# PSUM banks by a table, and a new order of the items on every engine, in a transformer tower on one core

## The edit

The rotation is replaced by a table with five fields for each product: name, index, count per sequence, which sequence it belongs to, and its bank. The product that `take` waits for is now the last one before it in the table with the same bank. The item lists of TensorE, VectorE, ScalarE and GpSimd are each put into another order. The instructions of an item, and the number of items, are as before. The diff, cut to its core:

```diff
@@ job table @@
-    jobs = [value(2), value(3), rotary(1, 0)] + turned[0] + [rotary(1, 1), sums[0]]
-    jobs += scores[0] + [gate(0), states[0]] + [("x2_t_ready", c, 2, BACK) for c in range(2)] + [rotary(1, 2), rotary(1, 3), outs[0], sums[1]]
-    jobs += [hidden(0), rotary(2, 0), hidden(1), gate(1)] + turned[1] + [states[1], gn(0)]
-    jobs += [hidden(2), rotary(2, 1), hidden(3), ("emb_t_ready", 0, 1, NEXT)] + scores[1]
-    jobs += [gate(2)] + [("ln1_steps", 0, 4, NEXT)] + [hidden(4), rotary(2, 2), rotary(2, 3), outs[1], sums[2]]
-    jobs += [hidden(5), ("norm_t_ready", 0, 1, NEXT), gn(1), rotary(0, 0, NEXT)] + turned[2]
-    jobs += [states[2], rotary(0, 1, NEXT)] + scores[2] + [rotary(0, 2, NEXT), rotary(0, 3, NEXT), outs[2], gn(2)]
-    jobs += [value(0, NEXT), value(1, NEXT)]
-    while len(jobs) % RING:
-        jobs.insert(len(jobs) // 2, IDLE)
...
+JOBS = [
+    ("v_ready", 2, 4, 0, 1),
+    ("v_ready", 3, 4, 0, 5),
+    ("rotary_products", 4, 12, 0, 0),
+    ("k_t_ready", 0, 6, 0, 4),
+    ("k_t_ready", 1, 6, 0, 3),
+    ("rotary_products", 5, 12, 0, 5),
+    ("gate_ready", 0, 3, 0, 2),
+    ("state_sums", 2, 9, 0, 4),
...
+    ("rotary_products", 8, 12, 0, 0),
...
+    ("k_t_ready", 3, 6, 0, 0),
...
+    ("gn_steps", 0, 18, 0, 0),
...
+    ("att_ready", 1, 3, 0, 5),
...
+    ("gn_steps", 6, 18, 0, 5),
...
+]
+def home(name, index):
+    return JOBS[job(name, index)][4]
-    turn = 0
+    turn, mine = 0, JOBS[q][4]
     while True:
-        q -= RING
+        q -= 1
         if q < 0:
             q += len(JOBS)
             turn -= 1
-        name, index, count, of = JOBS[q]
-        if name is None:
+        name, index, count, of, where = JOBS[q]
+        if where != mine:
             continue
...
@@ bank_of, take @@
-            return bank[job(name, index) % RING]
+            return bank[home(name, index)]
...
-            return bank[q % RING]
+            return bank[JOBS[q][4]]
@@ GpSimd body @@
                 b = i - 1
                 if has_back:
                     rsqrt_ln2(b)
+                if has_next:
+                    pool.wait_ge(s_ln1, 4 * (i + 1))
+                    gather(i + 1)
                 rotate(i, 1, 0)
                 rotate(i, 1, 1)
-                if has_next:
-                    pool.wait_ge(s_ln1, 4 * (i + 1))
-                    gather(i + 1)
                 rotate(i, 1, 2)
                 rotate(i, 1, 3)
                 rotate(i, 2, 0)
@@ -529,9 +555,9 @@
                 rotate(i, 2, 1)
                 if has_next:
                     rsqrt_ln1(i + 1)
+                rsqrt_gn(i, 1)
                 rotate(i, 2, 2)
                 rotate(i, 2, 3)
-                rsqrt_gn(i, 1)
                 if has_next:
                     rotate(i + 1, 0, 0)
                     rotate(i + 1, 0, 1)
@@ ScalarE body @@
                 keep_embeddings(i)
+                if has_back:
+                    h2_class_rows(b)
                 v_evac(i, 2)
                 v_evac(i, 3)
-                if has_back:
-                    h2_class_rows(b)
                 keys_evac(i, 0)
+                gate_tanh(i, 0)
                 if has_back:
                     x2_norm(b)
-                gate_tanh(i, 0)
                 state_evac(i, 0)
                 if has_back:
                     x2_evac(b)
                 swap_halves(i, 1, 0)
-                att_evac(i, 0)
                 swap_halves(i, 1, 1)
                 if has_back:
                     gelu(b, 0)
                     gelu(b, 1)
+                att_evac(i, 0)
+                keys_evac(i, 1)
+                if has_back:
+                    gelu(b, 2)
+                state_evac(i, 1)
+                if has_back:
+                    gelu(b, 3)
                 gate_tanh(i, 1)
-                keys_evac(i, 1)
-                state_evac(i, 1)
-                if has_back:
-                    gelu(b, 2)
-                if has_back:
-                    gelu(b, 3)
                 if has_next:
                     emb_evac(i + 1)
+                if has_back:
+                    gelu(b, 4)
                 gn_apply(i, 0)
+                swap_halves(i, 2, 0)
+                swap_halves(i, 2, 1)
                 gate_tanh(i, 2)
-                if has_back:
-                    gelu(b, 4)
-                swap_halves(i, 2, 0)
                 att_evac(i, 1)
-                swap_halves(i, 2, 1)
...
@@ TensorE body @@
                 project(i, 1, 0)
                 turn_keys(i, 0)
                 project(i, 1, 1)
+                project_gate(i, 0)
                 key_values(i, 0)
                 scores(i, 0, 0)
                 scores(i, 0, 1)
-                project_gate(i, 0)
                 turn_states(i, 0)
                 if has_back:
                     turn_x2(b)
                 project(i, 1, 2)
                 project(i, 1, 3)
+                project(i, 2, 0)
                 outputs(i, 0)
                 key_values(i, 1)
                 if has_back:
                     hidden(b, 0)
-                project(i, 2, 0)
-                if has_back:
                     hidden(b, 1)
                 project_gate(i, 1)
                 turn_keys(i, 1)
-                turn_states(i, 1)
-                gn_moments(i, 0)
                 if has_back:
                     hidden(b, 2)
                 project(i, 2, 1)
+                turn_states(i, 1)
                 if has_back:
                     hidden(b, 3)
+                gn_moments(i, 0)
+                if has_back:
+                    hidden(b, 4)
                 if has_next:
                     turn_embeddings(i + 1)
                 scores(i, 1, 0)
                 scores(i, 1, 1)
+                if has_next:
+                    gram_products(i + 1)
                 project_gate(i, 2)
-                if has_next:
-                    gram_products(i + 1)
-                if has_back:
-                    hidden(b, 4)
                 project(i, 2, 2)
                 project(i, 2, 3)
+                key_values(i, 2)
                 outputs(i, 1)
-                key_values(i, 2)
                 if has_back:
                     hidden(b, 5)
+                    second_layer(b, 0)
+                gn_moments(i, 1)
+                if has_back:
+                    second_layer(b, 1)
                 if has_next:
                     turn_norm(i + 1)
-                if has_back:
-                    second_layer(b, 0)
-                if has_back:
-                    second_layer(b, 1)
-                gn_moments(i, 1)
+                turn_keys(i, 2)
                 if has_next:
                     project(i + 1, 0, 0, NEXT)
-                turn_keys(i, 2)
-                turn_states(i, 2)
-                if has_next:
                     project(i + 1, 0, 1, NEXT)
                 scores(i, 2, 0)
+                if has_next:
+                    project(i + 1, 0, 2, NEXT)
+                residual(i, 0)
+                turn_states(i, 2)
                 scores(i, 2, 1)
-                residual(i, 0)
-                if has_next:
-                    project(i + 1, 0, 2, NEXT)
+                if has_next:
                     project(i + 1, 0, 3, NEXT)
                 if has_back:
                     second_layer(b, 2)
                 outputs(i, 2)
                 if has_back:
                     second_layer(b, 3)
+                gn_moments(i, 2)
+                if has_next:
+                    project_v(i + 1, 0, NEXT)
+                    project_v(i + 1, 1, NEXT)
                 out_project(i, 0, (0, 1))
-                gn_moments(i, 2)
-                if has_next:
-                    project_v(i + 1, 0, NEXT)
+                residual(i, 1)
                 out_project(i, 1, (0, 1))
-                residual(i, 1)
                 out_project(i, 2, (0, 1))
                 out_project(i, 3, (0, 1))
-                if has_next:
-                    project_v(i + 1, 1, NEXT)
-                for t in range(NT):
-                    out_project(i, t, (2,))
-
+                out_project(i, 0, (2,))
+                out_project(i, 1, (2,))
+                out_project(i, 2, (2,))
+                out_project(i, 3, (2,))
 
@@ VectorE body @@
                     shift_ln2(b)
                 rotary(i, 1, 1)
                 state_sums(i, 0)
+                gate_product(i, 0)
                 mask(i, 0)
-                gate_product(i, 0)
                 if has_back:
                     low_x2(b)
                 rotary(i, 1, 2)
+                rotary(i, 1, 3)
+                rotary(i, 2, 0)
                 state_sums(i, 1)
-                rotary(i, 1, 3)
                 channel_statistics(i, 0)
-                rotary(i, 2, 0)
+                rotary(i, 2, 1)
+                if has_next:
+                    split_embeddings(i + 1)
+                head_moments(i, 0)
                 gate_product(i, 1)
-                head_moments(i, 0)
-                if has_next:
```

(155 more changed lines are left out.)

## The program it belongs to

```python
def reference(x, ...):
    h = _L0_tok_ref(x, embed_table, proj_up)              # embed_table[x] (rank 64) @ proj_up.T -> (32, 512, 192)
    h = h + _L0_attn_ref(_layernorm(h, axis=-1), Wq, Wk, Wv, Wg, Wo, gn_weight, gn_bias)
    h = h + _L0_ffn_ref(_layernorm(h, axis=-1), fc1_w, fc1_b, fc2_w, fc2_b, ...)
    return h

def _L0_attn_ref(x, ...):
    Q, K = _xpos(x @ Wq, 1.0), _xpos(x @ Wk, -1.0)        # 6 heads of 128
    V = x @ Wv                                            # 6 heads of 64
    scores = einsum('bihd,bjhd->bhij', Q, K) * 128 ** (-0.5) * decay_mask
    g = einsum('bhij,bjhv->bihv', scores, V)              # then normalised over all of a head's (64, 512) values
    gate = silu(x @ Wg)
    return normed * gate @ Wo                             # 384 -> 192

def _L0_ffn_ref(x, ...):
    patch_out = gelu(x[:, 6:] @ fc1_w.T + fc1_b) @ fc2_w.T + fc2_b     # 192 -> 768 -> 192
    cls_out = ...                                         # 6 class tokens, routed between two pairs of weights
    return concatenate([cls_out, patch_out], axis=1)
```

## Where the time went without the edit

| | before |
|---|---|
| time, median of 3 runs | 1669.41 us (1668.98 to 1673.03) |
| profiled execution, its own time | 1669.97 us |
| span of its profile | 1668.1 us |
| granted TensorE clock, mean | 0.991 |
| TensorE matmul busy | 1607.0 us (96%) |
| TensorE weight load busy (overlaps matmul) | 1447.9 us (87%) |
| VectorE busy | 1360.9 us (82%) |
| ScalarE busy | 883.0 us (53%) |
| GpSimd busy | 736.9 us (44%) |
| DMA traffic | 34.40 MB, mean 21 GB/s |

### Its profile

The page is one execution under the profiler, slowest core; times in us unless marked ns, Lnnn a source line. Parts: engine busy times, 40 slices in busy tenths (PEclk is TensorE's granted clock), DMA queues, the critical chain, the costliest instruction groups (busy, mean ns, idle before and its releaser), DMA issues.

```text
span 1668.1 us, 38471 instructions
## 1 busy us (share of the span) xinstructions
PE 1607.0 (96%) x12676; PEld 1447.9 (87%) x12676; DVE 1360.9 (82%) x3105; ACT 883.0 (53%) x1618; POOL 736.9 (44%) x678
## 2 busy tenths in 40 slices
PE   6799999999999999999999999999999999999988
PEld 3689998888999888999988899988889998889877
DVE  2888888888888888888888888888888888888852
ACT  3455555555555555555565555556555555555533
POOL 1544445444444544444454444444444444444310
PEclk9899999999999999999999999999999999999999
DMA  8000000000000000000000000000000000000042
GB/s 224 4 5 13 12 10 8 13 8 13 13 11 11 8 13 8 13 13 10 12 8 9 12 13 13 10 13 8 8 13 13 13 10 8 13 8 13 10 131 80
DMA packets 45092, 34.40 MB, mean 21 GB/s; under 512 B 10320, under 2 KB 40976, under 8 KB 44880
## 3 DMA queue, kind: packets, MB, share of 16 engines
q1 hardware_dynamic: 40976, 29.94, 6.5%
q0 software_dynamic: 4096, 4.20, 1.4%
HBM read 21.24 MB, written 12.88 MB: 20 GB/s over the span
## 4 chain that ended last, share of the span: by engine, by line
PE 85%; DVE 8%; issue 3%; ACT 3%; DMA 1%; POOL 0%; ACTq 0%; DVEq 0%; POOLq 0%
PE resid L959 15%; PE ring L895 11%; PE resid L926 7%; PE ring L947 6%; PE ring L907 6%; PE ring L911 4%; PE ring L949 4%; PE ring L864 4%; PE ring L876 3%; PE ring L831 3%; PE ring L832 3%; PE ring L827 3%; PE ring L828 2%; PE ring L937 2%; DVE rot_c L1201 2%
## 5 line engine op out<-in xcount | busy, mean ns | idle before, releaser
L514 POOL TENSOR_TENSOR q_t<-rot_c,rot_s 128x512 f32<-128x512 f32 x192 | 245.1, 1277 | 273.6 <-DVE rot_s L1202 270.1
L514 POOL TENSOR_TENSOR kr<-rot_c,rot_s 128x512 f32<-128x512 f32 x192 | 243.9, 1277 | 229.3 <-DVE rot_s L1197 229.3
L959 PE MATMUL resid<-fc,hid 128*128 128x192 f32 x1536 | 271.1, 329 | 0.0
L959 PEld LDWEIGHTS resid<-fc,hid 128*128 128x128 f32 x1536 | 249.4, 190 | 8.1 <-issue 5.3
L674 ACT ACTIVATE hid<-ring,fc_b 128x512 f32<-128x512 f32 x192 | 132.1, 688 | 149.5 <-PE ring L949 146.0
L895 PE MATMUL ring<-q_t,k_t 128*128 128x128 f32 x1536 | 190.5, 277 | 0.0
L895 PEld LDWEIGHTS ring<-q_t,k_t 128*128 128x128 f32 x1536 | 179.3, 192 | 5.8 <-issue 5.5
L614 ACT ACTIVATE k_t<-ring 128x512 f32<-128x512 f32 x192 | 104.5, 598 | 146.8 <-PE ring L864 146.8
L947 PE MATMUL ring<-x_t,fc_hi 128*128 128x512 f32 x576 | 177.6, 417 | 1.4 <-DVE x_t L1292 1.4
L596 ACT ACTIVATE v<-ring 128x384 f32<-128x384 f32 x128 | 59.4, 490 | 189.0 <-PE ring L839 189.0
L1202 DVE TENSOR_TENSOR rot_s<-rot_s,sin_q 128x512 f32<-128x512 f32 x192 | 153.6, 800 | 0.0
(11 more groups left out here) (157 smaller groups left out, 3490.3 us busy)
## 6 DMA issues: line engine op xcount, KB each, us to landing
out<-res SPq DMA_DIRECT2D x32, 192.0 KB, 2.0
out<-res SPq DMA_DIRECT2D x32, 96.0 KB
out<-res SPq DMA_DIRECT2D x32, 91.5 KB
emb<-in_table,ids POOLq DMA_INDIRECT x128
sin_q<-in_sin_t SPq DMA_DIRECT2D x6, 256.0 KB, 7.1
sin_k<-in_sin_t SPq DMA_DIRECT2D x3, 512.0 KB, 6.8
sin_k<-in_ain_t SPq DMA_DIRECT2D x4, 384.0 KB, 5.1
sin_q<-in_ain_t SPq DMA_DIRECT2D x4, 384.0 KB, 6.7
```

Source lines behind the costliest of these rows:

```text
L514: nc.gpsimd.tensor_tensor(o, rot_c[:, n % 3, :], rot_s[:, n % 3, :], ALU.add).then_inc(s_rot, 1)
L959: last = mm(hb[t // 2][:, (t % 2) * D:(t % 2 + 1) * D], hid[:, m, t * P:(t + 1) * P], fc2[:, m, :], start=False, stop=m == NF - 1, skip_gr ...
```

## Measured

The kernel needs nearly the same time, 0.42% less.

The changed kernel takes 1661.18 us (median of 11 executions, 1658.72 to 1666.48), the kernel before 1669.09 us (11 executions). The ratio is 0.9958, with a 95% interval of 0.9943 to 0.9972: 0.4% faster, half of what was forecast. The profiled execution took 1665.59 us, with a span of 1663.8 us and a mean granted clock of 0.991.

The account below looks back on a forecast made before the run. The prediction took TensorE to bound the kernel where the change acts: 1669.4 us, minus 20.0 us of head-mean wait, plus 6 us of new waits, makes 1655 us, range 1646 to 1674 us; faster by over 0.3% with 0.66.

Parts of the forecast that it names:

- What bounds the kernel: TensorE, busy 1225.20 of 1243.00 us in the steady stretch; no matmul is removed, so only its idle time can be won.
- The term won: TensorE's wait at the small head-mean matmul, 20.0 us over 31 sequences, about 0.65 us each, was expected to go.
- That the bank was the whole of it: Head-mean product of the first pair: its wait is a bank wait, which the table's bank 0 and TensorE's order remove.
- The term given back: New waits at the last scores and the second layer, 0.2 us per sequence, 31 x 0.2 = 6 us.
- The way to the other side: Deferred first query rotation delays the last scores 1.1 us per sequence, 34 us in all: 1683 us; slower given 0.20.
- The range: Whole kernel: 1646 to 1674 us, from no new wait to 0.8 us of new waits per sequence.

## Looking back

### Why the prediction had the direction right and the size wrong

The kernel got faster by 0.4% because TensorE no longer waits at the head mean of the first pair, the small product that averages the group-norm statistics of a head: 0.82 us of each sequence. It got no faster than that because the new order of GpSimd's list, one of the four orders that changed, gave most of the gain back. With GpSimd's list alone put back as it was, the kernel takes 1640.70 us, against 1661.18 us as changed and 1669.09 us before. So the bank table and the orders of the other three engines are worth 0.78 us of a sequence (48.93 to 48.15), and GpSimd's order takes back 0.56 us (48.15 to 48.71).

- **What bounds the kernel.** The prediction said TensorE, and that only its idle time can be won. That held: with every matmul kept, the run with GpSimd's list put back, the fastest of all, has TensorE busy 1242.59 us of 1243.00.
- **The term won.** The prediction gave 20.0 us for the wait at the head mean of the first pair, whose PSUM bank VectorE still had to read, and expected all of it to go. It went, and it was larger, 31 x 0.82 = 25 us: the list of waits leaves out the part that the modelled end of the matmul ahead covers. For the same reason that list doesn't show that in the loop TensorE also stood 0.33 us of each sequence at the second residual product, for VectorE's result; that stands only among the waits of the weight loads.
- **That the bank was the whole of it.** In the kernel before, moving that product alone took away its 0.82 us, but only 0.40 us stayed won (1657.78 us); TensorE waited for the split embeddings instead, as VectorE splits them after the head moments. With the split moved ahead as well it was 0.51 us (1653.61 us). So orders of TensorE and VectorE had to move together. What the rest of the table and of the new orders adds, 0.27 us up to 0.78, wasn't taken apart.
- **The term given back, the step that failed.** The prediction allowed 0.2 us of new waits per sequence, at the last scores and at the second layer: 6 us. Measured were 0.56 us, 31 x 0.56 = 17 us, and at neither place. (The rest of the 20.5 us between 1661.18 and 1640.70 us fits one sequence with a long pause of GpSimd: 53.20 us as changed, 49.05 with the list put back.)
  - The gathers of the next sequence's embeddings, 0.26 us. The prediction didn't speak of them. Ahead of the two key rotations of the second pair they hold GpSimd for 4.8 us, and TensorE's key-value products of that pair wait for the second rotation. With the gathers behind the rotations again the kernel took 1650.72 us, a sequence 48.45 us.
  - The group-norm root ahead of the two query rotations of the last pair, 0.30 us (48.45 to 48.15 us, with the gathers already back). The prediction named this move, and had the wrong engine paying. TensorE never waits for those rotations at the last scores. They run at the same time as VectorE's head factors of the second pair, where a 128x1 product takes 1.22 us in place of 0.16. VectorE has no break from there to the channel statistics of the last pair and delivers them 0.31 us later than with the old order, in which the first rotation still delays one small product. TensorE stands 0.35 us for them at the last head mean.
- **The way to the other side.** The prediction's slow case had TensorE wait 1.1 us at the last scores because of the deferred rotation. That wait is zero in the trace: in the median sequence the first query rotation ends 1.0 us before the first of those scores starts.
- **The range.** Its low end, 1646 us, was named as the case without a new wait; that sum is 1669.4 - 20.0 = 1649 us. That 1661.18 us lies in the range is in part luck: the gain was larger than counted (0.78 us of a sequence, 24 us against 20), and so was the loss (17 us against 6).

Filling TensorE's wait at the last head mean with other work won nothing. With the first value projection moved ahead of that product the kernel took 1661.79 us (1654.87 with the gathers back as well), but that edit made a new bank wait of its own. With a free bank for the head mean and the gathers back it took 1653.04 us, a sequence 48.42 us against 48.45: the wait moved to the next product that needs VectorE, 0.33 us at the second residual product. It went only when VectorE was on time.

Not separated: 0.37 us of a sequence. Waits of 0.82 and 0.33 us went, and 0.78 was won; some products take longer in the new order, such as the gram products of the embeddings, 0.48 us in place of 0.39. The spread of the changed kernel's executions, 1658.72 to 1666.48 us, where the four of the fastest run kept within 1 us, isn't explained either.

### What to carry to other kernels

When the lists of several engines are reordered at once, cost each list by itself, above all that of an engine with slack: here GpSimd, 45% busy, gave back over two thirds of what the rest had won, once by making TensorE wait for work behind slow gathers and once by running beside small operations of a busy VectorE. Read a wait from start to start on the timeline and among the weight loads' waits, since the list of matmul waits showed 0.56 us of one wait of 0.82 and nothing of another of 0.33. If a wait only moves when it is filled, the engine that releases it is late, and the cause lies in what that engine did before.

### What the runs showed of the hardware

- VectorE against GpSimd. A VectorE operation with two inputs in SBUF is held while GpSimd adds two tiles from SBUF: in the changed kernel a 128x1 product took 1.22 us (0.16 alone) and ended at 862.85, with the end of GpSimd's second addition at 862.83. The 128x512 query product takes 0.68 us alone and 1.38 us beside such an addition. The masks (one input in PSUM) kept their 0.68 us each beside GpSimd's key rotations. The Trainium skill says the same on the page "SBUF — State Buffer", section "Who interferes with whom": a VectorE instruction with two SBUF inputs contends with a GpSimd instruction that reads SBUF, and one with a single SBUF input, outside the two-port modes, doesn't. The trace agrees on both counts. GpSimd can be the one that is held: beside VectorE's gating product of two SBUF tiles, a key rotation took 1.72 us in place of 1.28 in the median sequence.
- The gathers. One indirect DMA of a 128-token tile holds GpSimd's list for some 0.95 us (the first of four 1.02), and 0.30 us more pass to the next. Once in the stretch of the loop, the second of four came 3.28 us after the end of the first, in the kernel before and in the changed one alike. In the changed kernel, GpSimd's rows there:

```profile
1367.62 1.02 POOL L513 DMA_INDIRECT emb<-in_table,ids  x1 [0.17 <-issue]
1371.92 0.95 POOL L513 DMA_INDIRECT emb<-in_table,ids  x1 [3.28 <-issue]
1373.18 0.95 POOL L513 DMA_INDIRECT emb<-in_table,ids  x1 [0.30 <-issue]
```

That sequence took 51.00 us before, 53.20 with the gathers ahead of the key rotations, and 49.37 with them behind (the changed kernel otherwise). What holds GpSimd there isn't shown.
